# Loading the window bases in pairs, and without their bounds check, in the two edge sweeps of a graph network kernel

## The chip, the cores and the metric

The kernel runs on one core of one Trainium2 chip. The metric is the device time of one execution in microseconds. Names of engines in the profile: PE is TensorE, DVE is VectorE, ACT is ScalarE, POOL is GpSimd, SP is SyncE.

## The reference, cut to what matters

Two graph layers over 6,250 nodes with 256 features and 206,250 edges sorted by their target node. Both layers gather a row per edge, weigh it, and sum the rows of one target:

```python
h = jnp.maximum(_layernorm(x, axis=-1), 0.0)
msgs = edge_vals[:, None] * h[edge_src]                       # layer 0, edge_vals = edge_weight
agg = jax.ops.segment_sum(msgs, edge_dst, num_segments=N)
y = relu(batchnorm((agg + eps * h) @ w1.T)) @ w2.T            # then * n_norm, batchnorm, relu, + h
...
messages = msg_ang * msg_rad                                  # layer 1: gathered rows, 4 parts, radial weight
agg = jax.ops.segment_sum(messages, edge_dst, num_segments=N)
```

## The kernel before, in words

Edges are cut into superblocks of 512 (4 columns j of 128). A superblock's targets lie in a window of 32 nodes that begins at a base address kept in `m.base_i`. For a superblock GpSimd gathers 4 x 128 rows from a table in HBM by indirect DMAs (`L715` in the first sweep, `L1097` in the second) into one of four slots of `m.rows`; VectorE builds 0/1 or weighted selection matrices (`select`, `L858`/`L863` and `L1179`/`L1185`); TensorE multiplies them with the rows (`L762`, `L1128`), ScalarE copies the sums out, TensorE turns them (`L773`, `L1143`), and VectorE adds them into the window of the resident accumulator (`L915`, `L1225`/`L1227`). The window's address is not known when the kernel is built: VectorE's sequencer reads the base from SBUF into a register and uses it as an address.

**Sweep one** (`sweep_one`) has 25 turns of 16 steps (`TURNS`, `MACRO`) and a last part of 4. In steps 0 to 11 of a turn the superblocks are gathered. They are summed in pairs (`sum_pair`, at odd steps: pair 1, 3, ..., 11), and `add_pair` adds a pair's two windows one step later, at steps 2, 4, ..., 12. The other four superblocks of a turn go without a gather: look-ups (`L901` on DVE, `L726` on PE, steps 0 to 3) build a dense matrix, `multiply` (`L736`, steps 4 to 11) multiplies it with a resident table, and the 16 chunk results of the previous turn are added two at a time by `add_dense` (`L926`) at steps 4 to 11, with bases of `m.base8_i`. In the last part the 16 chunks are added in groups of 6, 5 and 5.

What sets the order around the change: each engine runs its stream in order, and the steps are tied by semaphores. POOL may gather into a slot when the pair that used it was summed (`sums_ready`); `sum_pair` waits for the rows, for `sel_ready` of DVE and for the copy of the sums before it; the mask of step u on DVE waits for PE's edge count of step u - 1 (`count_ready`, `L780`); at every fourth step PE multiplies a degree update (`L801`) that waits for `degrees` on DVE (`L934` to `L938`); `add_pair` waits for `turn_pair` (`L773`). A turn on DVE ends with a loop branch, and the next begins with copies (`L948` to `L950`).

**Sweep two** (`sweep_two`) gathers all 403 superblocks; each step of DVE loads one base, selects, computes the radial coefficients (`L1193` to `L1197`), and adds two windows.

The bases are loaded here:

```python
bases = [dve.value_load(m.base_i[0:1, bass.ds(t + s, 1)], min_val=0, max_val=NPAD - W) for s in range(2)]
```

Of the kernel before, what the change touches and what calls it, by code (L numbers as in the profile page):

```python
# [35 lines left out]
CHUNKS = DENSE * J  # L36
ALL_CHUNKS = TURNS * CHUNKS
WD = 8
W = 32
PAIRS = -(-N // (2 * P))  # L40
NPAD = PAIRS * 2 * P
# [31 lines left out]
class Memory:  # L73

    def __init__(self, nc, ctx):
# [3 lines left out]
        def dram(name, shape):  # L80
            return nc.dram_tensor(name, shape, f32).ap()
# [124 lines left out]
        self.x2_tab = dram("x2_tab", [NPAD, D])  # L206
        self.h2_tab = dram("h2_tab", [NPAD, D])
        self.norm_row = dram("norm_row", [1, NPAD])

def sems(nc, ctx, *names):
# [420 lines left out]
def sweep_one(nc, m, idx_rows):  # L632
# [3 lines left out]
    with ctx:  # L636
# [27 lines left out]
        def run_of(r, i, u):  # L664
            return r * RUNS + i * GATHERED + u
# [10 lines left out]
        def addition_of(r, i, c):  # L676
            return r * round_additions + i * CHUNKS + c
# [172 lines left out]
        def _(dve):  # L850
# [53 lines left out]
            def add_pair(r, i, u, dense_before):  # L904

                run = run_of(r, i, u - 1)
                t = i * MACRO + u - 1
                dve.wait_ge(dense_added, addition_of(r, i, dense_before) + 1)
                dve.wait_ge(sumsT_ready, run + 2)
                dve.sem_inc(mark_d, 1)  # L910
                bases = [dve.value_load(m.base_i[0:1, bass.ds(t + s, 1)], min_val=0, max_val=NPAD - W) for s in range(2)]
                for s, base in enumerate(bases):
                    dve.wait_ge(added, run + 3 + s)
                    window = m.agg3[:, 0:2, bass.ds(base, W)]
                    nc.vector.tensor_tensor(window, window, sumsT[u // 2 % 2][:, :, s, :], ALU.add).then_inc(added, 1)  # L915

            def add_dense(r, i, chunks, pairs_before):

                dve.wait_ge(dense_moved, r * TURNS + i + 1)
                dve.wait_ge(added, run_of(r, i, 2 * pairs_before) + 3)  # L920
                dve.sem_inc(mark_d, 1)
                bases = [dve.value_load(m.base8_i[0:1, bass.ds(i * CHUNKS + c, 1)], min_val=0, max_val=NPAD - WD) for c in chunks]
                for c, base in zip(chunks, bases):
                    dve.wait_ge(dense_added, addition_of(r, i, c) + 1)
                    window = m.agg3[:, 0:2, bass.ds(base, WD)]
                    nc.vector.tensor_tensor(window, window, m.denseT_sb[:, :, WD * c:WD * (c + 1)], ALU.add  # L926
                                            ).then_inc(dense_added, 1)
# [13 lines left out]
            def step(r, i, u):  # L941
# [15 lines left out]
                if last_turn(i):  # L957
                    before = len(final_additions.get(1, ())) if u == 2 else 0
                    if u == 2:
                        add_pair(r, i, 1, before)  # L960
                    if u in final_additions:
                        add_dense(r, i, final_additions[u], u // 2)
                    if a == SLOTS - 1:
                        degrees(r, i, q)
                        add_pair(r, i, 3, CHUNKS)
                    return
# [4 lines left out]
                if u % 2 == 0 and 2 <= u <= GATHERED:  # L971
                    add_pair(r, i, u - 1, min(max(2 * u - 8, 0), CHUNKS))
                if u in additions:
                    add_dense(r, i, additions[u], u // 2)
# [44 lines left out]
def sweep_two(nc, m, idx_rows, emb_rows, attr_rows):  # L1019
# [3 lines left out]
    with ctx:  # L1023
# [14 lines left out]
        def sb_of(r, i, u):  # L1038
            return r * SB + i * MACRO + u
# [4 lines left out]
        def uses_ahead(r, i, u):  # L1044

            if last_turn(i) and u + ahead >= LAST_SB:
                return 0, half_uses(r + 1, 0, 0)
            q = (u + ahead) // SLOTS
            return q % 2, half_uses(r, i, q)
# [122 lines left out]
        @block.vector  # L1172
        def _(dve):
            dve.sem_inc(added, 2)

            def select(t, b, count):

                rel = m.rel[:, bass.ds(t, 1), :].rearrange("p t j -> p (t j)")
                nc.vector.tensor_tensor(m.maskf[:, b], m.iota[:, :].unsqueeze(1).to_broadcast([P, J, W]),  # L1179
                                        rel.unsqueeze(2).to_broadcast([P, J, W]), ALU.is_equal).then_inc(mask_ready, 1)  # L1180
                dve.wait_ge(mask_ready, count + 1)
                dve.wait_ge(coef_ready, count + 1)
                dve.sem_inc(mark_d, 1)
                c = m.coef[:, b, :, :]
                nc.vector.tensor_tensor(m.sel[:, b], m.maskf[:, b].unsqueeze(2).to_broadcast([P, J, 4, W]),  # L1185
                                        c.unsqueeze(3).to_broadcast([P, J, 4, W]), ALU.mult).then_inc(sel_ready, 1)

            def coefficients(n, b, h, a):

                dve.wait_ge(hid_sb, n + 1)  # L1190
                dve.sem_inc(mark_d, 1)
                hid = m.hid[:, b, :].rearrange("p (j k) -> p j k", j=J)
                nc.vector.tensor_tensor(hid, hid, m.fc2[:, :].unsqueeze(1).to_broadcast([P, J, HID]), ALU.mult).then_inc(weighed, 1)  # L1193
                dve.wait_ge(weighed, n + 1)
                nc.vector.tensor_reduce(m.radial[:, b, :], hid, AX.X, ALU.add).then_inc(rad_ready, 1)
                dve.wait_ge(rad_ready, n + 1)
                nc.vector.tensor_tensor(m.coef[:, b, :, :],  # L1197
                                        m.attr[:, h, 4 * J * a:4 * J * (a + 1)].rearrange("p (j c) -> p j c", j=J),
                                        m.radial[:, b, :].unsqueeze(2).to_broadcast([P, J, 4]), ALU.mult).then_inc(coef_ready, 1)

            nc.vector.tensor_copy(m.iota[:, :], m.iota0[:, :])
            nc.vector.tensor_copy(m.base_f[:, :], m.base_bc[0:1, 0:SB])
            nc.vector.tensor_copy(m.base_i[:, :], m.base_bc[0:1, 0:SB]).then_inc(chain, 1)
            dve.wait_ge(chain, 1)
            for n in range(ahead):
                coefficients(n, n, 0, n)
            select(0, 0, 0)

            def step(r, i, u):
                t, g, b = i * MACRO + u, sb_of(r, i, u), u % 2  # L1210
                base = dve.value_load(m.base_i[0:1, bass.ds(t, 1)], min_val=0, max_val=NPAD - W)

                select(t + 1, 1 - b, g + 1)
                h, uses = uses_ahead(r, i, u)
                if (u + ahead) % SLOTS == 0:
                    dve.wait_ge(attr_landed[h], 16 * uses + 16)
                    dve.sem_inc(mark_d, 1)
                coefficients(g + ahead, b, h, (u + ahead) % SLOTS)
                dve.wait_ge(added, g + 2)  # L1220
                dve.wait_ge(sumsT_ready, g + 1)

                new = bass.AP(tensor=m.ps[2 + b], offset=0, ap=[[512, P], [P + W, 4], [1, W]])
                window = m.acc[:, 4, bass.ds(base, W)]
                nc.vector.tensor_tensor(window, window, m.ps[2 + b][:, P:P + W], ALU.add)  # L1225
                window = m.acc[:, 0:4, bass.ds(base, W)]
                nc.vector.tensor_tensor(window, window, new, ALU.add).then_inc(added, 1)  # L1227

            rounds = dve.value_load(m.rounds_i[0:1, 0:1], min_val=1, max_val=KROUND)
            with dve.Fori(0, rounds) as r:  # L1230
                with dve.Fori(0, TURNS) as i:
                    for u in range(MACRO):
                        step(r, i, u)
                for u in range(LAST_SB):
                    step(r, TURNS, u)

                dve.wait_ge(sel_ready, (r + 1) * SB + 1)
                nc.vector.tensor_scalar_add(m.iota[:, :], m.iota[:, :], float(W))
                nc.vector.tensor_scalar(m.base_f[:, :], m.base_f[:, :], float(W), float(NPAD - W),
                                        ALU.add, ALU.min).then_inc(chain, 1)  # L1240
                dve.wait_ge(chain, 2 * r + 2)
                nc.vector.tensor_copy(m.base_i[:, :], m.base_f[:, :]).then_inc(chain, 1)
                dve.wait_ge(chain, 2 * r + 3)
# [404 lines left out]
```

## Time and profile before

| | |
|---|---|
| median of 3 runs | 4231.56 us (4223.64 to 4232.4) |
| the profiled execution, its own time | 4227.56 us |
| its span (first to last instruction) | 4225.7 us |
| share of the span: PE, POOL, DVE, ACT | 75%, 68%, 44%, 18% |
| mean granted clock of TensorE | 0.840 |
| sweep one, about | 124 to 1898 us |
| sweep two, about | 2037 to 4163 us |

Busy shares count instructions of the engines alone; time that a sequencer spends on registers, loads and waits shows as idle time of its engine, with "issue" as its releaser.

### The profile page before, as it was taken

To read this page: it belongs to the slowest core of one execution; us is meant where nothing else is said; L and a number is where in the kernel's file an instruction comes from. 1 tells how busy PE (TensorE), PEld (TensorE's weight loads), DVE (VectorE), ACT (ScalarE), POOL (GpSimd) and SP (SyncE) were. 2 spreads that over 40 slices of the span, in tenths; PEclk is the share of its full clock that TensorE was granted. 3 is DMA by queue.
4 is the path that set the end of the run, shared out by engine and by line. 5 is a ranking of instruction groups with operands and counts; after the bars stand their busy time and mean duration, and the time that the engine had idled before them with its cause. 6 is when DMAs were issued, how large, how long until landed. Compare 5 with 4: busy or idle time off the path is not lost. (4 is left out here: it accounts for less than half of the span.)

```text
span 4225.7 us, 66363 instructions
## 1 busy us (share of the span) xinstructions
PE 3149.6 (75%) x14944; PEld 2126.3 (50%) x14944; DVE 1859.4 (44%) x5768; ACT 773.8 (18%) x2103; POOL 2869.5 (68%) x2879
## 2 busy tenths in 40 slices
PE   6776777686768677755687877777777777777778
PEld 5454545454545454533455554555455455545547
DVE  7333333333333333347544444444444444444443
ACT  4211111111111111115311111111111111111110
POOL 2666667676767676742677777777777777777772
PEclk9898989898989898977778788887888887888888
DMA  5333333232323232325433333333333333333335
GB/s 182 114 91 89 91 89 97 88 96 88 96 88 96 87 97 88 96 69 168 131 106 105 106 106 105 105 108 105 106 107 106 105 105 106 106 105 105 106 106 157
DMA packets 237752, 444.58 MB, mean 105 GB/s; under 512 B 90540, under 2 KB 141808, under 8 KB 237468
## 3 DMA queue, kind: packets, MB, share of 16 engines
q0 software_dynamic: 135552, 370.33, 29.6%
q1 hardware_dynamic: 95408, 66.46, 5.4%
q10 hardware_dynamic: 6636, 6.40, 0.4%
q14 instruction: 142, 1.16, 0.1%
q8 instruction: 14, 0.23, 0.0%
HBM read 410.33 MB, written 32.64 MB: 105 GB/s over the span
## 5 line engine op out<-in xcount | busy, mean ns | idle before, releaser
L1097 POOL DMA_INDIRECT rows<-h_tab,idx x1612 | 1623.4, 1007 | 497.1 <-issue 429.1
L715 POOL DMA_INDIRECT rows<-g_tab,idx x1212 | 1178.0, 972 | 574.6 <-issue 361.8
L1128 PE MATMUL bank<-rows,work 128*128 128x256 f32 x3232 | 1088.5, 496 | 466.9 <-DMA rows<-h_tab,idx 464.4
L1128 PEld LDWEIGHTS bank<-rows,work 128*128 128x128 f32 x3232 | 769.4, 250 | 677.8 <-issue 545.8
L736 PE MATMUL bank<-big,work 128*128 128x256 f32 x2450 | 601.1, 397 | 0.0
L1193 DVE TENSOR_TENSOR scratch<-scratch,fc 128x256 f32<-128x256 f32 x406 | 173.5, 427 | 802.3 <-ACT scratch L1154 800.5
L726 PE MATMUL bank<-big 128*128 128x392 f32 x800 | 369.1, 596 | 203.1 <-DVE big L901 194.8
L736 PEld LDWEIGHTS bank<-big,work 128*128 128x128 f32 x2450 | 462.1, 195 | 103.6 <-issue 42.8
L1164 ACT ACTIVATE work<-bank 128x64 f32<-128x64 f32 x404 | 90.5, 224 | 1628.1 <-PE bank L1128 1628.1
L726 PEld LDWEIGHTS bank<-big 128*128 128x128 f32 x800 | 156.5, 221 | 374.7 <-issue 352.3
L1108 PE MATMUL bank<-scratch 40*128 40x256 f32 x812 | 318.9, 476 | 7.8 <-PEq L1399 7.3
L1185 DVE TENSOR_TENSOR work<-work,scratch 128x512 f32<-128x512 f32 x405 | 280.2, 692 | 72.8 <-DVE work L1179 72.8
L835 ACT ACTIVATE work<-bank 128x392 f32<-128x392 f32 x400 | 199.0, 497 | 577.6 <-PE bank L726 577.6
L1143 PE MATMUL bank<-ident,work 128*128 128x128 f32 x1616 | 276.0, 297 | 16.5
L1143 PEld LDWEIGHTS bank<-ident,work 128*128 128x128 f32 x1616 | 182.3, 149 | 182.3 <-issue 182.3
L901 DVE TENSOR_SCALAR big<-iota_d,cols 128x392 f32<-128x392 f32 x400 | 188.8, 493 | 137.6 <-PE bank L726 136.3
L1108 PEld LDWEIGHTS bank<-scratch 40*128 40x128 f32 x812 | 136.5, 210 | 185.2 <-issue 184.0
L926 DVE TENSOR_TENSOR big<-big 128x16 f32 x416 | 74.4, 179 | 352.6 <-issue 322.7
L1179 DVE TENSOR_TENSOR work<-iota,rel 128x128 f32<-128x128 f32 x405 | 118.5, 293 | 236.5 <-issue 236.5
L762 PE MATMUL bank<-rows,sel 128*32 128x256 f32 x2432 | 175.1, 395 | 34.9 <-DMA rows<-g_tab,idx 23.3
L829 ACT ACTIVATE big<-bank 128x256 f32<-128x256 f32 x152 | 58.4, 384 | 763.5 <-PE bank L762 763.5
L915 DVE TENSOR_TENSOR big<-big,bank 128x64 f32 x304 | 67.4, 222 | 292.1 <-issue 268.9
(175 smaller groups left out, 2485.8 us busy)
## 6 DMA issues: line engine op xcount, KB each, us to landing
rows<-h_tab,idx POOLq DMA_INDIRECT x1612
rows<-g_tab,idx POOLq DMA_INDIRECT x1212
scratch<-in_emb_rows SPq DMA_DIRECT2D x101, 80.0 KB
xh_tab<-rows SPq DMA_DIRECT2D x25, 256.0 KB, 2.2
g_tab<-big SPq DMA_DIRECT2D x25, 256.0 KB, 2.3
big<-xh_tab SPq DMA_DIRECT2D x5, 1280.0 KB, 14.2
x_tab<-rows SPq DMA_DIRECT2D x25, 256.0 KB, 2.1
h_tab<-rows SPq DMA_DIRECT2D x25, 256.0 KB, 2.2
```

Source lines behind the costliest of these rows:

```text
L715: pool.indirect_dma_start(out=m.rows[:, a, j, :], out_offset=None, in_=m.g_tab, in_offset=bass.IndirectOffsetOnAxis(ap=m.idx[:, q, J * a + ...
L726: nc.tensor.matmul(looked_up[c % 2], m.dense_lo[:, c, :], m.dense_sel[:, c % 2, :], start=True, stop=True).then_inc(build_ready, 1)
L736: last = nc.tensor.matmul(dense, m.dense_a[:, t, :], m.g_res[:, t, :], start=(t == 0), stop=(t == NTILES - 1))
L762: last = nc.tensor.matmul(sums[at0:at0 + W], m.sel0[:, v % SLOTS, j, :], m.rows[:, v % SLOTS, j, :], start=(k == 0), stop=(k == 1))
L835: nc.scalar.activation(m.dense_a[:, :, WD * c:WD * (c + 1)], looked_up[c % 2].rearrange("p (t n) -> p t n", n=WD), ACT.Copy).then_inc(a_sb, 1)
L901: nc.vector.tensor_scalar(m.dense_sel[:, c % 2, :], m.iota_d[:, :], m.cols[:, 0, c:c + 1], m.cols[:, 1, c:c + 1], ALU.is_equal, ALU.mult). ...
L1097: pool.indirect_dma_start(out=m.rows[:, a, j, :], out_offset=None, in_=m.h2_tab, in_offset=bass.IndirectOffsetOnAxis(ap=m.idx[:, q, J * a ...
L1108: nc.tensor.matmul(hidden, m.emb[0:J * EMB, h, P * a:P * (a + 1)], m.fc1[0:J * EMB, :], start=True, stop=True).then_inc(hid_ready, 1)
L1128: last = nc.tensor.matmul(sums[b], m.sel[:, b, j, :, :].rearrange("p c n -> p (c n)"), m.rows[:, a, j, :], start=(j == 0), stop=(j == J - 1))
L1143: last = nc.tensor.transpose(m.ps[2 + b][:, P * k:P * (k + 1)], m.agg_sb[:, b, MUL * col:MUL * (col + 2)], m.ident[:, :])
L1185: nc.vector.tensor_tensor(m.sel[:, b], m.maskf[:, b].unsqueeze(2).to_broadcast([P, J, 4, W]), c.unsqueeze(3).to_broadcast([P, J, 4, W]), A ...
L1193: nc.vector.tensor_tensor(hid, hid, m.fc2[:, :].unsqueeze(1).to_broadcast([P, J, HID]), ALU.mult).then_inc(weighed, 1)
```

## The change

Both bases of a pair, and both of two chunks (6 or 5 in the last part), come with one call that names a run of neighbouring words. The bounds check is left out; the bounds are still told to the builder. Sweep two's single base comes through the same function.

```diff
+def window_bases(nc, held, width):
+
+    return nc.values_load_multi_w_load_instructions(
+        held, engines=[mybir.EngineType.DVE], min_val=0, max_val=NPAD - width,
+        skip_runtime_bounds_check_because="a window's base is held to this range when it is made")[1]
...
-                bases = [dve.value_load(m.base_i[0:1, bass.ds(t + s, 1)], min_val=0, max_val=NPAD - W) for s in range(2)]
+                bases = window_bases(nc, m.base_i[0:1, bass.ds(t, 2)], W)
...
-                bases = [dve.value_load(m.base8_i[0:1, bass.ds(i * CHUNKS + c, 1)], min_val=0, max_val=NPAD - WD) for c in chunks]
+                bases = window_bases(nc, m.base8_i[0:1, bass.ds(i * CHUNKS + chunks[0], len(chunks))], WD)
...
-                base = dve.value_load(m.base_i[0:1, bass.ds(t, 1)], min_val=0, max_val=NPAD - W)
+                base, = window_bases(nc, m.base_i[0:1, bass.ds(t, 1)], W)
```

## Rows read from the trace of the kernel before

**Rows 1.** The page's costliest groups: the gathers of both sweeps (count | busy, mean ns | idle before, releaser).

```profile
L1097 POOL DMA_INDIRECT rows<-h_tab,idx x1612 | 1623.4, 1007 | 497.1 <-issue 429.1
L715 POOL DMA_INDIRECT rows<-g_tab,idx x1212 | 1178.0, 972 | 574.6 <-issue 361.8
```

**Rows 2.** The waits, summed (total us, times, longest): two of sweep one.

```profile
POOL rows L715 <- PE bank L762: 212.7, 59, 9.3
...
PE bank L801 <- DVE deg_hiw L938: 120.5, 68, 12.5
```

**Rows 3.** Timeline of POOL: its restart, and the last gather before pair 11 (start, us).

```profile
978.00 0.95 POOL L715 DMA_INDIRECT rows<-g_tab,idx  x1 [7.99 <-PE bank L762]
...
1019.40 0.96 POOL L715 DMA_INDIRECT rows<-g_tab,idx  x1 [0.30 <-issue]
```

**Rows 4.** Timeline of PE in the same turn: pair 11, and the counts of steps 11 and 12.

```profile
1022.51 1.07 PE L762 MATMUL bank<-rows,sel 128*32 128x256 f32 x16 [2.40 <-DMA rows<-g_tab,idx]
...
1027.49 0.40 PE L780 MATMUL bank<-ones_b,maskb 128*32 128x1 bf16 x8
```

**Rows 5.** Timeline of DVE in the same turn: masks of steps 10 and 12, add_pair, next turn.

```profile
1020.60 0.28 DVE L858 TENSOR_TENSOR maskb<-iota,rel 128x128 bf16<-128x128 f32 x1
...
1029.74 0.28 DVE L858 TENSOR_TENSOR maskb<-iota,rel 128x128 bf16<-128x128 f32 x1
1032.22 0.58 DVE L915 TENSOR_TENSOR big<-big,bank 128x64 f32 x2 [2.19 <-issue]
...
1038.35 0.17 DVE L948 COPY cols<-big 128x16 f32 x1 [2.81 <-issue]
```

**Rows 6.** Timeline, the turns before and after: pair 11 on PE, step 12's mask on DVE.

```profile
951.65 1.07 PE L762 MATMUL bank<-rows,sel 128*32 128x256 f32 x16 [1.09 <-DVEq L866]
...
960.20 0.29 DVE L858 TENSOR_TENSOR maskb<-iota,rel 128x128 bf16<-128x128 f32 x1
...
1091.04 0.42 PE L762 MATMUL bank<-rows,sel 128*32 128x256 f32 x3
...
1099.17 0.28 DVE L858 TENSOR_TENSOR maskb<-iota,rel 128x128 bf16<-128x128 f32 x1
```

**Rows 7.** Timeline, a mask that does wait for PE's count.

```profile
906.88 0.25 PE L780 MATMUL bank<-ones_b,maskb 128*32 128x1 bf16 x4
...
907.39 0.29 DVE L858 TENSOR_TENSOR maskb<-iota,rel 128x128 bf16<-128x128 f32 x1 [1.49 <-PE bank L780]
```

**Rows 8.** Line L922 on DVE's sequencer (duration ns min/median/max; first, last start us).

```profile
L922 DVEq FUSED_REGOPS  x491: 64/190/190, 158.9 to 1888.3; - x164
L922 DVEq TENSOR_LOAD <-base_i x416: 297/301/323, 158.5 to 1887.9; - x139
L922 DVEq SEQ_ASSERT  x416: 23/23/23, 159.1 to 1888.5; - x139
L922 DVEq ALU_OP  x325: 40/40/40, 158.4 to 1856.3; - x163
```

**Rows 9.** The same line in the last part alone: a group of six bases.

```profile
L922 DVEq TENSOR_LOAD <-base_i x6: 297/301/323, 1871.9 to 1875.0; - x6
```

**Rows 10.** Line L980, the load of the number of rounds ahead of sweep one.

```profile
L980 DVEq TENSOR_LOAD <-rounds_i x1: 558/558/558, 124.9 to 124.9; - x1
```

**Rows 11.** Timeline of the last part: PE's counts, and DVE's mask of step 2.

```profile
1874.84 0.23 PE L780 MATMUL bank<-ones_b,maskb 128*32 128x1 bf16 x6
...
1877.51 0.29 DVE L858 TENSOR_TENSOR maskb<-iota,rel 128x128 bf16<-128x128 f32 x1
```

**Rows 12.** Timeline of PE in a later turn: pair 11 and the counts.

```profile
1438.69 1.94 PE L762 MATMUL bank<-rows,sel 128*32 128x256 f32 x16 [2.30 <-DMA rows<-g_tab,idx]
...
1445.09 0.27 PE L780 MATMUL bank<-ones_b,maskb 128*32 128x1 bf16 x8
```

**Rows 13.** Windows: length, busy of PE, PEld, DVE, ACT, POOL, granted clock, DMA share.

```profile
1022.00:1028.00 6.00, 5.49 (x45) 4.29 (x46) 1.92 (x8) 0.77 (x2) 4.76 (x5) 1.00 0.38 110
1438.00:1445.00 7.00, 6.31 (x36) 4.47 (x36) 2.09 (x9) 0.77 (x2) 5.22 (x6) 0.76 0.33 98
```

## The prediction

> **What bounds the kernel now.** I read the page's costliest groups first, then the summed waits, then the timeline of three consecutive turns of sweep one, then the sequencer's lines. Sweep two is POOL's: its gathers take 1623 us and the idle time ahead of them 497 us, 2120 us together, and nearly all of that idle time is "issue", 0.3 us between two gathers, not a wait for another engine [rows 1]. DVE loads a base there once a step, in the shadow of 5.2 us of gathers; whatever it saves is idle time. Only the last blocks after the last gather could show it, under 1 us; I count nothing.
>
> Sweep one is different. Its gathers take 1178 us, and the idle time is larger: 212.7 us of it is a wait for PE's `L762` [rows 1, 2]. The timeline shows where. Once a turn POOL stands some 8 us, until pair 1 is summed [rows 3]. From that restart POOL sets the pace up to pair 11: the last gather that pair 11 needs ends at 1020.36, and PE, which had waited 2.40 us for rows, starts at 1022.51, 2.15 us after it [rows 3, 4]. After pair 11 nobody waits for rows. PE finishes steps 11 and 12 at 1027.89, 5.38 us after the pair's start, but DVE's mask of step 12 starts at 1029.74 [rows 4, 5]. So DVE is late by itself: it comes out of its address loads, which show as idle "issue" time of 2.19 us ahead of `add_pair` [rows 5]. From that mask to the next turn's first copy DVE is never held by PE, and the next turn's look-ups, pair 1 and POOL's restart hang on that copy. Thus a turn is: restart to pair 11 (POOL), pair 11 to mask 12 (DVE now), mask 12 to the next turn (DVE), start of turn to pair 1 (DVE and PE in alternation, no bases loaded before it).
>
> **The price of one base.** A base in a loop turn costs an ALU_OP of 0.040, a TENSOR_LOAD of 0.301, a FUSED_REGOPS of 0.190 and a SEQ_ASSERT of 0.023 us [rows 8], 0.55 us of durations. Their pitch is longer: in the last part six loads start from 1871.9 to 1875.0 with no ALU_OP between, 3.1 / 5 = 0.62 us each [rows 9], against 0.51 of durations, so each instruction carries about 0.035 us more. With the ALU_OP (0.075) a base is 0.69 us and a group of two 1.38 us. After the change a group is one ALU_OP and one load, 0.075 + 0.335 = 0.41 us. Saved: **0.97 us a group**, 14 groups a turn.
>
> Two things are not shown by the trace. A load of two words: at best it costs what one does (0.30), at worst twice that (0.60; the slowest load of one word is 0.558 [rows 10]). I take the first, as a load's 0.3 us for four bytes looks like a latency. And the comparison's 0.190 us is long against the 0.064 us of the shortest FUSED_REGOPS of this line [rows 8]: up to 0.126 us of it may be waiting for the loaded value, which the next address computation would then pay. At the lower bound a group saves 0.97 - 0.30 - 0.13 = 0.54 us; above 0.97 I see nothing. Less than nothing needs a load dearer than any row, see the rivals.
>
> **What of it lies on the path.**
> 1. Start of turn to pair 11: the groups of steps 2 to 10 are covered by POOL's 32 gathers from the restart. What DVE gains there lets PE be ready for pair 11 earlier, and PE then waits longer for the rows. Of the 120.5 us that PE waits at `L801` for DVE [rows 2] much will go the same way. Worth nothing by itself.
> 2. Pair 11 to mask 12. With DVE early enough, the mask follows PE's count: 5.38 us, and 0.26 us from the end of a count to a mask that waits for it (907.13 to 907.39 [rows 7]), 5.64 us. Now it is 960.20 - 951.65 = 8.55, 1029.74 - 1022.51 = 7.23 and 1099.17 - 1091.04 = 8.13 us in three turns [rows 4 to 6]. Gains 2.91, 1.59 and 2.49, mean 2.33 us. Three groups lie between masks 10 and 12 (`add_pair` of step 10, `add_dense` of 10 and 11), 3 x 0.97 = 2.91 us, and more before them, so DVE can get there; by the lower bound it needs the earlier ones as well.
> 3. `add_pair` of step 12, wholly on the path: 0.97 us.
> 4. Sum 3.30 us a turn, 25 turns: 82.5 us. POOL is not in the way: it still stands about 8 - 3.3 = 4.7 us at each pair 1.
> 5. The last part (groups of 6, 2, 5, 5, 2, no ALU_OP). The six save 3.4 us on DVE, but the mask of step 2 now starts at 1877.51 and PE's count ends at 1875.07 [rows 11], so 1877.51 - 1875.33 = 2.2 us. The others: 0.9 + 2.75 + 2.75 + 0.9 (each group n x 0.62 - 0.335). Together 9.5 us.
>
> **What takes part of it back.** PE's longer wait ahead of pair 11 is paid in clock. In two turns PE waited about the same for rows (2.40 and 2.30 us). In one the granted clock stayed at 1.00 and PE needed 5.38 us from pair 11 to the counts; in the other the mean was 0.76, half rate for part of it, and it needed 1445.36 - 1438.69 = 6.67 us [rows 4, 12, 13]. Now this costs nothing, as DVE is later still; after the change PE's time is the path, so each such turn loses 1.29 us. PE's wait will be 2 to 4 us in every turn, so I take it in three turns of four: 0.75 x 25 x 1.29 = 24 us.
>
> Total: 82.5 + 9.5 - 24 = **68 us**. The profiled execution took 4227.6 us, which gives 4160; it is 4.0 us under the median of the runs, against which the same sum gives 4164. I predict 4160 us.
>
> The Trainium skill, in "TensorE: Matmul & The Clock Gate", section "HAM oscillation — how this bites in real kernels", says that a DMA wait between bursts of matmuls sends the clock back to half rate, so that the next burst starts cold, every time round the loop. By that rule all 25 turns would pay 1.29 us, the total would be 60 us and the time 4168; the two turns above bear it out by halves, one cold and one not.
>
> **The rivals.**
> - *The clock takes most of it.* The half rate lasts longer than in the row, twice as long in each turn: 25 x 2.58 = 64.5 us of 92 are lost, 27 us stay, 4200 us. For it: PE's wait grows beyond the 2.3 us of the row. Against: PE is densely busy once the rows are there. The rule of the Trainium skill named above speaks for it too.
> - *More is gained.* No half rate at all in steps 11 and 12, and PE, no longer held at `L801`, also reaches pairs 1 and 3 at full clock more often: 92 us and up to 1 us a turn more, 4110 to 4136 us.
> - *Nothing on the path.* If POOL's work were the bound of a turn, DVE's gain would all be idle time: 4228 us. Against: 212.7 us of waiting for PE in POOL's row. It could also come about if the call makes one load for each base and only the check goes; then a group saves 0.56 us, which changes the size and not the sign.
> - *Slower: a load of several words is dear.* Above 0.30 + 0.97 = 1.27 us for two words each group costs more than now. At 2.0 us, 0.73 us more a group, with DVE the pace from step 10 on (four groups), it would be 25 x 4 x 0.73 = 73 us slower, 4300 us. Nothing in the trace is near it: of 416 loads of one word at `L922` the worst took 0.323, and the one of the rounds 0.558 us [rows 8, 10].
>
> **How the numbers follow.** The likeliest (gain of 40 to 92 us) 0.66; the clock takes most (gain 9 to 40) 0.15; more gained 0.10; within 0.2% 0.05; slower 0.04. A measurement of this kernel tells about 0.2%, 8 us, from no change. Faster 0.91, same 0.05, slower 0.04. The range leaves out part of the tails: 4117 (110 us gained) to 4200 (27 us); the likeliest's own is 4136 to 4188.
>
> **What would show it.** In the profile after: one TENSOR_LOAD at 0.30 us for a group, no SEQ_ASSERT at these lines; "issue" ahead of `L926` and `L915` shorter by 0.97 us a group (2.19 to 1.2 us at step 12); POOL's wait for `L762` down from 213 to about 120 to 150 us; sweep one shorter by 68 us, sweep two the same; DVE's mask of step 12 waiting for PE's `L780`, 5.6 or 6.9 us after pair 11; PE waiting more for `rows`. I would be wrong if a load of two words took 0.6 us or more, if mask 12 came later than 7 us after pair 11 because DVE still set it, or if POOL's gathers in either sweep changed their mean by 0.02 us (1612 x 0.02 = 32 us) as DVE's work moves against them.

## The result and the profile after

| | before | after |
|---|---|---|
| median | 4229.52 us (4223.64 to 4232.4) | 4097.38 us (4094.25 to 4101.77) |
| profiled execution, its span | 4227.56, 4225.7 us | 4098.86, 4096.8 us |
| sweep one ends at | 1897.7 us | 1784.8 us |
| sweep two, first gather to last | 2114.5 us | 2094.1 us |
| after the last gather | 74.3 us | 78.5 us |

The ratio is 0.969, with a 95% interval from 0.9673 to 0.9707. The kernel gained 132 us by the medians and 128.7 by the profiled executions. The prediction said 68, and its range ended at 4117, so the time fell below the range. Lines of the changed kernel are 7 higher than before (`L955` is the former `L948`), and the loads are at `L213`.

The page's gathers, as in [rows 1]: sweep two's became 12 ns shorter, sweep one's 11 ns longer, and sweep one's idle time ahead of them fell by 118.5 us. The line ahead of them is the queue over which instructions are fetched; it had 142 packets and 1.16 MB before.

```profile
q14 instruction: 21, 0.16, 0.0%
...
L1104 POOL DMA_INDIRECT rows<-h_tab,idx x1612 | 1603.3, 995 | 496.8 <-issue 437.3
L722 POOL DMA_INDIRECT rows<-g_tab,idx x1212 | 1190.9, 983 | 456.1 <-issue 361.4
```

The summed waits (total us, times, longest), as in [rows 2]: both waits shrank, and PE's wait for rows is a new large one (before: 23.3 us, 11 times). POOL's wait fell by 118 us to 94.7, where the prediction had 120 to 150.

```profile
PE bank L769 <- DMA rows<-g_tab,idx: 95.7, 52, 3.2
POOL rows L722 <- PE bank L769: 94.7, 55, 4.8
...
PE bank L808 <- DVE deg_hiw L945: 60.4, 26, 5.8
```

The new loads by stretches (duration ns min/median/max, then first and last start): groups of two in the turns up to 1750 us, then from the last part the group of six and a group of five, and sweep two's single bases:

```profile
L213 DVEq TENSOR_LOAD <-base_i x348: 520/534/564, 148.3 to 1748.5; - x174
...
L213 DVEq TENSOR_LOAD <-base_i x1: 835/835/835, 1766.2 to 1766.2; - x1
...
L213 DVEq TENSOR_LOAD <-base_i x1: 1186/1186/1186, 1775.1 to 1775.1; - x1
...
L213 DVEq TENSOR_LOAD <-base_i x404: 299/305/325, 1928.3 to 4028.2; - x135
```

A load of two words takes 0.53 us against 0.30 for one. The second word costs 0.23 us, not nothing and not another 0.30. Six words took 0.84 us, and five took more, 1.19. The Trainium skill, in "Runtime: NRT & Kernel Launch", section "Instruction fetch mechanics", says that a bulk load of registers takes about 200 ns for each of them; the second word here (0.23) and the five words (0.24 each) are near it, the six (0.14 each) are not.

One turn, to be laid beside [rows 4, 5]. PE's timeline:

```profile
970.13 1.07 PE L769 MATMUL bank<-rows,sel 128*32 128x256 f32 x16 [2.69 <-DMA rows<-g_tab,idx]
971.13 4.11 PE L743 MATMUL bank<-big,work 128*128 128x256 f32 x10
...
976.78 0.27 PE L787 MATMUL bank<-ones_b,maskb 128*32 128x1 bf16 x8
```

DVE's timeline in the same turn:

```profile
977.26 0.29 DVE L865 TENSOR_TENSOR maskb<-iota,rel 128x128 bf16<-128x128 f32 x1 [5.54 <-PE bank L787]
978.65 0.57 DVE L922 TENSOR_TENSOR big<-big,bank 128x64 f32 x2 [1.10 <-issue]
...
982.44 0.17 DVE L955 COPY cols<-big 128x16 f32 x1 [0.30 <-issue]
```

And the window over its pair 11 to mask 12 (columns as in [rows 13]):

```profile
970.00:977.30 7.30, 7.17 (x46) 5.36 (x46) 1.09 (x4) 0.77 (x2) 5.47 (x7) 0.77 0.38 108
```

The last gather that pair 11 needs ends 2.03 to 2.18 us before it, as in [rows 3, 4], so POOL still sets pair 11. Mask 12 now waits for PE's count, 7.13 us after pair 11, because the granted clock was at half rate for part of the stretch (mean 0.77). The next turn's first copy comes 5.18 us after the mask, where it came 8.61 us after it in [rows 5]. The idle time right ahead of the copy is 0.30 us in place of 2.81. The next table has means in us over turns 2 to 24. In it, and wherever these pieces are given below, a turn is counted from its copy into `window_at` (`L949` before, `L956` after), 0.25 us behind its first copy; the idle time is the mean over all 24 returns to the loop's top:

| piece of a turn | before | after |
|---|---|---|
| start of turn to pair 11 | 52.36 | 52.57 |
| pair 11 to mask 12 | 8.16 | 7.09 |
| mask 12 to the next turn | 8.95 | 5.34 |
| of it, idle just ahead of the next turn's first copy | 2.88 | 0.30 |

The turn's period, over all 24 pairs of turns (the first turn is longer than the rest), fell from 69.76 to 65.37 us, 24 x 4.39 = 105 us. The last part fell from 28.1 to 20.9 us, sweep two by 20.4 us, and after the last gather 4.2 us were lost again. Together 105.4 + 7.2 + 20.4 - 4.2 = 128.8 us, which is the gain; the last full turn's 3.0 us, not in this sum, and the 2.6 us by which the first turn starts later about cancel.

So two things are in the result that the prediction's sum did not have. The first is 2.6 us a turn in the idle time ahead of the first copy, which no load or check precedes; 24 x 2.58 = 62 us. `L955`, its first line and the sum of its idle times (us, times):

```profile
L955 DVE COPY cols<-big x25: 167/175/212, 130.1 to 1698.9; 128x16 f32 x25
...
  issue: 7.3, 24
```

Before, the same line had 24 idle times too, of 69.2 us in all. What stands there is only the branch back to the loop's top. The trace of before has five instruction packets of 8 KB in each turn. This is the DMA view of before over the 70 us of one turn, and over the 7 us around its branch (packets, MB, share):

```profile
q14 instruction: 5, 0.04, 0.2%
...
q14 instruction: 2, 0.02, 1.1%
```

In the turn of [rows 5] the branch is issued at 1035.42, a packet starts at 1036.42, and DVE's next instruction, the first of the loop, comes at 1038.22; the second packet starts at 1038.85, when DVE is running again.

After, sweep one has none from the second turn on. DVE's loop body is 400 instructions long before and 316 after: 14 groups a turn, six instructions fewer in each. The second thing is sweep two's 20 us.

### The profile page after: what moved, and what is told of

Its sections match the earlier page's. It is cut to its first block and busy times, and to the rows that moved or that the text cites. A ratio compares the mean times of both kernels' runs of the same rounds, so it can differ in the third digit from the quotient of the medians.

```text
span 4096.8 us, 63400 instructions
## 1 busy us (share of the span) xinstructions
PE 3166.8 (77%) x14944; PEld 2136.8 (52%) x14944; DVE 1879.1 (46%) x5768; ACT 773.6 (19%) x2103; POOL 2862.2 (70%) x2879
## 5 line engine op out<-in xcount | busy, mean ns | idle before, releaser
L1104 POOL DMA_INDIRECT rows<-h_tab,idx x1612 | 1603.3, 995 | 496.8 <-issue 437.3
L722 POOL DMA_INDIRECT rows<-g_tab,idx x1212 | 1190.9, 983 | 456.1 <-issue 361.4
L743 PE MATMUL bank<-big,work 128*128 128x256 f32 x2450 | 616.8, 404 | 0.0
L743 PEld LDWEIGHTS bank<-big,work 128*128 128x128 f32 x2450 | 473.7, 200 | 110.2 <-issue 45.1
L733 PE MATMUL bank<-big 128*128 128x392 f32 x800 | 358.7, 582 | 133.5 <-DVE big L908 125.6
L865 DVE TENSOR_TENSOR maskb<-iota,rel 128x128 bf16<-128x128 f32 x406 | 120.0, 296 | 409.0 <-PE bank L787 384.2
L908 DVE TENSOR_SCALAR big<-iota_d,cols 128x392 f32<-128x392 f32 x400 | 197.1, 513 | 131.2 <-PE bank L733 129.0
L1161 ACT ACTIVATE scratch<-bank 128x256 f32<-128x256 f32 x406 | 156.0, 384 | 143.1 <-PE bank L1115 143.0
L1202 DVE TENSOR_REDUCE radial<-scratch 128x4 f32<-128x256 f32 x406 | 170.5, 420 | 14.0
```

What stands on the lines that cost most here:

```text
L722: pool.indirect_dma_start(out=m.rows[:, a, j, :], out_offset=None, in_=m.g_tab, in_offset=bass.IndirectOffsetOnAxis(ap=m.idx[:, q, J * a + ...
L733: nc.tensor.matmul(looked_up[c % 2], m.dense_lo[:, c, :], m.dense_sel[:, c % 2, :], start=True, stop=True).then_inc(build_ready, 1)
L743: last = nc.tensor.matmul(dense, m.dense_a[:, t, :], m.g_res[:, t, :], start=(t == 0), stop=(t == NTILES - 1))
L908: nc.vector.tensor_scalar(m.dense_sel[:, c % 2, :], m.iota_d[:, :], m.cols[:, 0, c:c + 1], m.cols[:, 1, c:c + 1], ALU.is_equal, ALU.mult). ...
L1104: pool.indirect_dma_start(out=m.rows[:, a, j, :], out_offset=None, in_=m.h2_tab, in_offset=bass.IndirectOffsetOnAxis(ap=m.idx[:, q, J * a ...
```

## The experiments

Each kernel is the changed one with the edit shown; a NOP is an empty instruction (18 ns, with its spacing about 0.05 us). "Body" is the length of the vector engine's loop in sweep one, in instructions, counted in the built program. "Stall" is the mean idle time in us ahead of a turn's first copy, over the 24 returns to the loop's top; "gathers" is the mean of sweep two's, in ns. The runs stand in four groups that shared the runs of before: 4235.14 us for e1 to e4, 4231.47 for e5 to e8, 4229.71 for e9 to e11, 4234.7 for e12 and e13. As these differ by up to 5.5 us, kernels of different groups are better compared by their ratios. The pads are ahead of the work of a step and left out of the last part.

| kernel | body | stall | gathers | median | ratio (interval) |
|---|---|---|---|---|---|
| before | 400 | 2.88 | 1007 | 4229.52 | |
| the change | 316 | 0.30 | 995 | 4097.38 | 0.969 (0.9673 to 0.9707) |
| e1_pad84 | 400 | 2.94 | 997 | 4162.01 | 0.9831 (0.9812 to 0.985) |
| e2_no_check_single | 344 | 0.30 | 995 | 4088.43 | 0.9654 (0.9635 to 0.9673) |
| e3_pair_checked | 372 | 3.75 | 1006 | 4212.49 | 0.9941 (0.9918 to 0.9963) |
| e4_sweep_one_only | 316 | 0.30 | 1005 | 4119.83 | 0.9723 (0.9704 to 0.9741) |
| e5_sweep_two_only | 400 | 2.98 | 998 | 4216.64 | 0.9965 (0.9953 to 0.9978) |
| e6_pad36 | 352 | 0.30 | 997 | 4089.53 | 0.9666 (0.965 to 0.9682) |
| e7_skipped84 | 402 | 2.99 | 994 | 4169.98 | 0.9858 (0.9842 to 0.9875) |
| e8_single_then_six | 344 | 0.30 | 995 | 4091.1 | 0.967 (0.9654 to 0.9686) |
| e9_sweep_two_nops | 316 | 0.30 | 1001 | 4108.4 | 0.9709 (0.9688 to 0.973) |
| e10_pad44 | 360 | 0.30 | 993 | 4087.68 | 0.9671 (0.9653 to 0.9688) |
| e11_pad50 | 366 | 0.29 | 996 | 4087.81 | 0.9672 (0.9652 to 0.9691) |
| e12_moved70 | 316 | 3.22 | 995 | 4167.35 | 0.9852 (0.9821 to 0.9882) |
| e13_checked_moved118 | 372 | 0.29 | 1005 | 4109.27 | 0.9714 (0.9684 to 0.9744) |

**e1: the old length with the new loads.**

```diff
+                for _ in range(12 * (5 <= u < 12) if not last_turn(i) else 0):
+                    dve.nop(hint='pad')
```

> The changed kernel with 84 empty instructions of DVE's sequencer put back into a turn of sweep one, 12 at the start of each of steps 5 to 11; the loads and the missing checks stay as in the change. The turn's body is then 400 instructions long again, as before the change (316 after it). Theory A (the 2.8 us of idle time ahead of a turn's first copy was the fetch of a loop body that was too long, and went with the length): the idle time comes back, 2.5 us a turn or more, the instruction queue has some 140 packets again and not 21, and sweep one is 65 us longer, plus what the empty instructions themselves cost (84 x about 0.06 us a turn, mostly under POOL's gathers). Rival B (the branch had waited for the checks, or for the many single loads, to be done): the idle time stays at 0.3 us, and only the empty instructions' own time shows, 0 to 40 us.

65 us of the gain are gone by the medians, 60 by the ratios. The NOPs themselves cost 84 x 0.05 = 4 us of DVE's time in each turn, but between the steps 5 and 11, where DVE mostly waits; mask 12 comes even sooner after pair 11 (6.72 us against 7.09). What grew is mask 12 to the next turn, 8.36 us against 5.34. Its line `L955` and its instruction queue:

```profile
L955 DVE COPY cols<-big x25: 169/175/417, 129.6 to 1765.3; 128x16 f32 x25
...
  issue: 70.7, 24
```

```profile
q14 instruction: 142, 1.16, 0.1%
```

**e7: the same length, but not run.** The 84 NOPs stand once, behind a branch that jumps over them.

```diff
+                if u == 6 and not last_turn(i):
+                    with dve.If(r > 700):
+                        for _ in range(84):
+                            dve.nop(hint='pad')
```

> The changed kernel with 84 empty instructions placed in step 6 of a turn behind a branch that jumps over them: body of 402 instructions in length, but only three more are executed. Theory A (length of the loop body in memory counts): the idle time of 2.8 us ahead of the first copy and some 140 packets come back, 4160 us. Rival D (the number of instructions executed in a turn counts, or their time): as the changed kernel, 4098 us, with some 20 packets.

The stall is there, and the time is that of e1 and a little more. So it is not the work of 84 instructions, but the memory that they take up.

**e6, e10 and e11: where the limit is.** The edit is that of e1 with six NOPs in steps 5 to 10, eleven in 5 to 8, ten in 5 to 9.

> The changed kernel with 36 empty instructions in a turn of sweep one, 6 at each of steps 5 to 10: body of 352 instructions. The runs so far: no idle time ahead of the turn's first copy with bodies of 316 and 344 instructions, idle time with 372 and 400. If the limit lies above 352, the kernel stays within 3 us of the changed one, 4098 us, with some 20 packets in the instruction queue; if below, it loses about 60 us as with 84 empty instructions, with some 140 packets. A rival in which the empty instructions' own time was the cost of the first experiment would give 36/84 of its 64 us, 28 us.

> The changed kernel with 44 empty instructions in a turn of sweep one: body of 360 instructions. So far 352 is free of the idle time ahead of a turn and 372 has it. If the limit is above 360: 4090 to 4098 us and some 20 packets in the instruction queue; if not: 4155 us or more and some 140.

> As the one before, with 50 empty instructions, a body of 366. If the limit is above 366: 4090 to 4100 us; if not: 4155 us or more, 140 packets.

None of the three stalls; with e3 below the limit for this loop lies between 366 and 372 instructions. All three medians are 8 to 10 us under the change's (e6 had been expected within 3 us of it), but the intervals of the ratios overlap with its own. e10 and e11 have 140 packets on the instruction queue all the same, but in the time of sweep two. There they do no harm that could be measured (993 and 996 ns, 4088 us), as POOL sets sweep two's pace.

**e2 and e3: the two halves of the change.** e2 leaves the check out and loads each base by itself; e3 loads both at once and keeps the check.

```diff
-    return nc.values_load_multi_w_load_instructions(
-        held, engines=[mybir.EngineType.DVE], min_val=0, max_val=NPAD - width,
-        skip_runtime_bounds_check_because="a window's base is held to this range when it is made")[1]
+    return [v for s in range(held.free_size()) for v in nc.values_load_multi_w_load_instructions(
+        held[:, s:s + 1], engines=[mybir.EngineType.DVE], min_val=0, max_val=NPAD - width,
+        skip_runtime_bounds_check_because="a window's base is held to this range when it is made")[1]]
```

```diff
-        held, engines=[mybir.EngineType.DVE], min_val=0, max_val=NPAD - width,
-        skip_runtime_bounds_check_because="a window's base is held to this range when it is made")[1]
+        held, engines=[mybir.EngineType.DVE], min_val=0, max_val=NPAD - width)[1]
```

> The change without the pairing: no check of bounds, but one load for each base. Body of a turn 344 instructions. A group of two saves 0.97 - 0.335 - 0.075 = 0.56 us. Theory A with a limit above 344: no idle time ahead of the turn's first copy, about 2 x 0.41 us a turn more than the changed kernel at most, 4098 + 10 to 20 = 4108 to 4118 us. Theory A with a limit below 344: 4170 to 4180 us. Rival B (checks are what the branch waited for): no idle time either. The sweep-two part is the same as in the change, so its gathers should be as short as there (995 ns).

> The change with the checks kept: one load for two bases, then each base's comparison and assertion. Body of a turn 372 instructions. A group of two saves 0.41 us. Theory A with a limit above 372: idle time ahead of the first copy 0.3 us, 4130 us. Theory A with a limit below 372: 2.8 us, about 4200 us. Rival B (the checks): the idle time is there, about 4200 us. Sweep two has its check again, and so tells whether the check alone set its gathers' mean (1007 ns before, 995 after).

Leaving out the check alone gives all of the gain and by the medians 9 us more, where 10 to 20 us less had been expected; one load for two gives 23 us. That looks like a verdict on the check, but e13 shows that it is one on the stall.

**e4 and e5: one sweep alone.** The other sweep has its `value_load` back.

> The change in sweep one alone; sweep two loads its base with the check as before. If sweep two's 20 us came from DVE's shorter step there (its selections moving against POOL's gathers), they are lost: gathers at 1007 ns again, 4098 + 20 = 4118 us. If they came with the place or the time at which sweep two starts, or are scatter of single executions, the kernel stays at 4098 us. Sweep one must be as in the change, 1658 us.

> The kernel before with the change in sweep two alone: its single base comes without the check. Theory C (without the 0.25 us of check in each step, DVE's selection with its two operands in SBUF starts earlier against POOL's gathers, and fewer of them are stretched): gathers of sweep two at 995 ns and not 1007, the kernel 15 to 20 us faster than before, 4215 us; sweep one as before, with 2.9 us of idle time ahead of each turn. Rival (the prediction's own, POOL's work hides all of DVE's): no difference, 4235 us.

Sweep two's edit alone is worth 15 us (4231.5 to 4216.6), and taking it out of the change costs 22 us by the medians and 14 by the ratios; in the profiles sweep two is 17 us longer. Sweep two's gathers follow it:

```profile
L1104 POOL DMA_INDIRECT rows<-h_tab,idx x1612 | 1620.4, 1005 | 496.8 <-issue 434.0
```

That is e4, with the check in sweep two; the idle time is the same 497 us in all kernels. 10 ns x 1612 = 16 us.

**e8: single loads in the turns, six at once in the last part.** The edit is that of e2, for groups of one and two alone.

> A version to beat both: no checks, single loads in the turns (body of 344 instructions), and one load of six or five words in the last part, where six words took 1.19 us in the changed kernel and six single loads would take 6 x 0.34 = 2.0 us. Against the kernel with single loads everywhere (4088 us) it should gain the 1.8 us by which the changed kernel's last part was shorter (20.9 against 22.7 us): 4086 us. If the single loads' lead over the pairs (4088 against 4098 us) was scatter, it will come out near 4097 us.

The expectation has the words mixed up: in the changed kernel six took 0.84 us and five 1.19, and so they do here. The last part is 20.8 us (e2 22.7), but the total isn't better than that of e2 (4091 and 4088, their intervals overlap). Nothing follows from it.

**e9: NOPs in the place of sweep two's check.**

```diff
+                for _ in range(5):
+                    dve.nop(hint='pad')
```

> The changed kernel with five empty instructions after the load of the base in each step of sweep two, in the place of the check that was there (a comparison and an assertion took 0.28 us from start to start; five empty instructions take about as long). Theory C (the 20 us of sweep two came from when DVE's selection falls against POOL's gathers, that is from the 0.28 us, not from the check as such): the gathers' mean goes back from 995 to about 1006 ns and the kernel loses 15 to 20 us, 4115 us. Rival (the check's instructions themselves disturb POOL): 995 ns and 4098 us.

The gathers are 1001 ns, between 995 and 1005 to 1007, and sweep two is 10 us longer than after the change. Five instructions of no content bring back half of the loss, so DVE's timing alone moves the gathers; whether the other half is timing too, or the check itself, this run doesn't show. It also fetched instructions in every pass of sweep two, so it mixes two things.

**e12 and e13: the loop moved.** Same loops, other places: 70 NOPs ahead of sweep one in the changed kernel, and 118 in e3, where they run once.

```diff
+            for _ in range(70):
+                dve.nop(hint='shift')
             rounds = dve.value_load(m.rounds_i[0:1, 0:1], min_val=1, max_val=KROUND)
```

> The changed kernel with 70 empty instructions ahead of sweep one's loop; the loop's body stays at 316 instructions, only its place in the instruction stream moves. In the traces DVE's 8 KB instruction packets come 128 instructions apart, and of the loop's body the block edges lie about 121, 249 and, as the runs with 366 and 372 instructions show, between 366 and 372 instructions after its start. Theory E (a loop is fetched again once its body runs over a third block edge): moved by 70, the third edge lies at 296 to 302, inside 316. The stall returns: 2.5 to 3.6 us ahead of a turn's first copy in 24 turns, 5 instruction packets a turn in sweep one, and a time of 4150 to 4175 us. Rival F (the body's length alone decides, with a limit between 366 and 372): no stall, 0.35 us, 4090 to 4105 us.

> The kernel with one load for a group and the checks kept (body 372, which stalled and took 4212 us), with 118 empty instructions ahead of sweep one's loop (5.5 us once, if nothing hides them). Theory E: the third block edge moves from 367 to 372 to 377 to 382 instructions after the loop's start, behind its end, and the stall goes: 0.35 us ahead of a turn's first copy in place of 3.75, 2 or 3 instruction packets in all of sweep one's turns, and 4125 to 4160 us. Rival F (length alone): 3.75 us stays, 4205 to 4220 us.

Both went the way of theory E. The change's own loop of 316 stalls when moved; its `L955` (the idle times here have the one ahead of the first turn in them; the 24 behind the branch are 3.22 us in the mean):

```profile
L955 DVE COPY cols<-w x25: 174/291/406, 130.9 to 1774.5; 128x16 f32 x25
...
  issue: 79.2, 25
```

The loop of 372 doesn't when moved. This is the timeline of e3 at a turn's start, then that of e13 (`L954` is the first copy in both):

```profile
964.94 0.17 DVE L954 COPY cols<-big 128x16 f32 x1 [3.59 <-issue]
```

```profile
978.82 0.18 DVE L954 COPY cols<-big 128x16 f32 x1 [0.28 <-issue]
```

e13 is 103 us faster than e3 (96 by the ratios) by nothing but 118 empty instructions, where 52 to 87 us were expected. Mask 12 to the next turn fell from 9.34 to 5.90 us, pair 11 to mask 12 from 6.80 to 6.22, and start to pair 11 from 52.90 to 52.66. The period, over all 24 pairs of turns, fell from 69.37 to 64.87: 24 x 4.50 = 108 us, of which the stall itself is 24 x 3.46 = 83. Some 7.5 us are given back ahead of the loop, where the empty instructions run.

**How the edges are found.** The 8 KB packets of before's sweep one start after its 500th, 628th and 757th DVE instruction, 128 apart (8 KB / 128 = 64 bytes each); the loop's body runs from the 381st to the 781st. Its branch is followed by one packet about 1 us later, while DVE stands, and by a second some ten instructions on. The after kernel has the first two packets of these and none later, as its loop ends at the 697th. So the loop stalls when its body runs over a third edge. That edge lies 366 to 372 instructions behind the loop's beginning, as e11 with 366 is free and e3 with 372 is not; the packets start 119, 247 and 376 behind it, so some 4 to 10 instructions late. e13's loop begins 118 later: its packets come 128 and 256 instructions in, its edges lie at about 123, 251 and 379, and its body of 372 has two of them. Sweep two fits the same rule. Its loop of 267 instructions begins in e10 at the 10,144th; packets come after the 10,164th, the 10,286th and the 10,412th, the branch is the 10,411th, and it fetches in every pass. In the changed kernel they come 59 and 188 instructions in, a third would come at 316, and it doesn't fetch. e9's loop is 347 long, over 316, and fetches. e2's begins one instruction earlier within its block than e10's, and just escapes.

The Trainium skill, "Runtime: NRT & Kernel Launch", section "Instruction fetch mechanics", says that a taken branch to a target outside a window of two 16 KiB blocks, 512 instructions in all, forces a fetch before the engine goes on. The traces agree with the mechanism, but not with the size: packets are of 8 KB, and three edges 128 apart are enough. Sweep one alone would also fit edges of 16 KiB, as then the first and the third edge of before would count, and two would make the stall. Both sweeps together don't. With each loop's body counted once, these two edges are at about the 495th and 751st instruction. In sweep two the first and third edge of the loops of e9 and e10 are at about the 1135th and 1391st, 640 further on, which is two and a half times 256. So of their three edges only the middle one would be one of 16 KiB, and yet both fetch in every pass. The longest body that was kept is e13's 372 instructions.

## Why the prediction was right or wrong

*What failed: the piece from mask 12 to the next turn.* The prediction took this piece as "DVE", fixed but for one group, and put 0.97 us there. It was 3.61 us. The row with the cause was on view in [rows 5], where the first copy of a turn has 2.81 us of "issue" ahead of it, and no step of the prediction asked what that was. It is the fetch of a loop that runs over a third block edge. The change made the loop 84 instructions shorter and took it away. e1, e7 and e12, each the changed loads with the stall put back, took 4162 to 4170 us; the prediction was 4160. So without this step the sum would have come out about right, but by luck: in e1's profile sweep one ends 49 us earlier than before, not 68, and sweep two is 17 us shorter, where the sum had nothing. The next points show the errors that cancelled.

*Sweep two: nothing counted, 20 us came.* The prediction said that what DVE saves there is idle time. DVE's is; but its instructions move against POOL's, and the gathers became 12 ns shorter. It had named this as a way to be wrong, with no price in the sum. Before, a gather under no DVE instruction took 957 ns (343 of them), one that met only the multiplication `L1185` 1107 (276), and one that met `L1179` too 961 (166), so it matters when they meet. After, gathers that met only that multiplication took 1040 ns (230); over 957 ns that is 19 us in all, where it was 41, and the difference is about what sweep two gained. The Trainium skill, "GPSIMD Engine Reference", section "Specifications", says that POOL shares its SBUF interfaces with DVE and that instructions with two SBUF inputs contend; `L1185` is one, and its 1107 ns agree. `L1179` is one too, and gathers that met it alone took 957 ns (179), so here not every such instruction stretches a gather; why `L1185` does wasn't found.

*The group's price: 0.97 said, 0.72 measured.* The load of two words is 0.53 us and not 0.30, so a group is 0.66 us with its ALU_OP instead of 0.41. The hidden wait that the lower bound had allowed for (0.13 us) isn't there: the address computation behind a load stayed at 0.05 us.

*The clock: right in kind, too small.* PE's wait ahead of pair 11 rose from 1.03 to 2.80 us in the mean, and its counts came 6.87 us after pair 11 in place of 6.49. Only 3 of 25 turns had the 5.2 us of full clock; three in four cold had been said. Five turns took over 8 us. Pair 11 to mask 12 fell to 7.09 us, with 6.61 predicted and 5.64 at full clock, so the clock took 25 x 1.45 = 36 us where 24 had been set down. That mask 12 would follow PE's count, and that POOL would set pair 11, was so.

*The last part: 9.5 said, 7.2 measured.* Its loads took 0.84, 0.54, 1.19, 1.19 and 0.52 us, where 0.30 each was assumed, 2.8 us more in all; the first of them was only partly on the path.

*The check buys nothing in sweep one once the stall is gone.* e13 keeps every check in sweep one and the change has none there; in the profiles sweep one ends at 1784.5 and 1784.8 us. e4, which like e13 has the check in sweep two, isn't faster either (4120 us against 4109, the intervals of the ratios overlap). So the 0.2 us of check for each base, which the prediction counted on the path, shows nowhere there. In e13 PE's counts come 5.99 us after pair 11, in the changed kernel 6.87, and 15 of its 25 turns have the 5.2 us of full clock. That PE keeps a better clock in this stretch when DVE is a bit later is what these numbers suggest; no run here sets the clock alone. The original loads with their checks, 400 instructions, were never run without the stall.

What stays open: e2, e6, e8, e10 and e11 all stand at 4088 to 4091 us, 6 to 10 under the change by the medians and 8 to 15 by the ratios, whose intervals touch or overlap with its own. All have sweep one's gathers shorter (965 to 977 ns, the change 983), but which meeting of DVE and POOL does it wasn't found. e10, e11 and e2 are the fastest, at 4087.7 to 4088.4 us, and can't be told apart.

## What to carry to other kernels

An idle time called "issue" right behind a loop's branch is a cost like any other: look at the instruction queue's packets in that window, and at how long the engine's loop body is. If packets come in every pass, a shorter body or another place for it may be worth more than the instructions that one saves. Before crediting a saving to the work removed, put its length back with empty instructions, and where the loop's place can matter, move it.

## What the runs showed of the hardware

- DVE's instructions came in packets of 8 KB, 128 instructions. A loop with three such edges in its body was fetched anew, five packets in each pass, and DVE stood 2.9 to 3.75 us at its branch; with two edges 0.3 us. 84 skipped instructions brought the stall back (2.99 us) as 84 that ran did (2.94).
- 118 empty instructions that run once made a kernel 103 us faster (4212 to 4109), and 70 made another 70 us slower (4097 to 4167).
- A register load on DVE took 0.30 us for one word and 0.53 for two; six words took 0.84 us, less than five words did (1.19), in every kernel that loaded so.
- The same fetches cost nothing that could be measured in sweep two, where POOL sets the pace (e10 and e11: gathers of 993 and 996 ns, the change 995).
